# A graph network's layers: two of eight columns looked up by TensorE in every chunk, in place of two and three in turn

## What was changed

`KPE` goes from (2, 3) to (2, 2). TensorE does 100 in place of 125 look-up matmuls per pair of chunks, POOL issues 12 in place of 11 gathers, and a one-hot tile is 512 in place of 640 wide. What is found in a chunk is 2 x 192 numbers per edge row, in one PSUM bank. The list of looked-up source indices (`pe_src`) has 202 rows in place of 303, written by two in place of three transfers. The scratch tiles that lie behind the one-hots in `arena` move accordingly.

```diff
--- before.py
+++ after.py
@@ -38,10 +38,11 @@
 LAST = E - (P - 1) * T
 
 ON_ACT = 4
-KPE = (2, 3)
+KPE = (2, 2)
 KMAX = max(KPE)
 WIDE = sum(KPE) * P
 PE_COLS = CH * KMAX
+NT = -(-PE_COLS // P)
 PIECES = 4
 NJ = 25
 NJA = 20
@@ -148,7 +149,7 @@
         src_row = dst_f[0:NQ, 0:WIDE].bitcast(F16).rearrange("q (b n) -> q b n", b=2)
         dst16 = union[:, T * H:T * H + T // 2 + 1].bitcast(F16)[:, 0:T + 1]
         src_cols = sb("src_cols", [P, PE_COLS])
-        src_T = sb("src_T", [P, 3, P], F16)
+        src_T = sb("src_T", [P, NT, P], F16)
         diag4 = sb("diag4", [P, H, P])
         flat4 = diag4[0:96, :, :].rearrange("p h n -> p (h n)")
         be_rows = flat4[:, 0:L * F].rearrange("p (l f) -> p l f", l=L)
@@ -425,7 +426,7 @@
             for g in range(NG):
                 if g == NG - 1:
                     sp.wait_ge(src_T_sb, 1)
-                    for i in range(3):
+                    for i in range(NT):
                         rows = min(P, PE_COLS - i * P)
                         sp.dma_start(pe_src[i * P:i * P + rows, :], src_T[0:rows, i, :]).then_inc(pe_src_out, 16)
                 sp.wait_ge(es_sb, 2 * g + 2)
@@ -502,7 +503,7 @@
                     sp.dma_start(src_row1[:, pair % 2, d * K1 * P:(d + 1) * K1 * P], of.partition_broadcast(NQ))\
                         .then_inc(src1_in[pair % 2], 16)
 
-            sp.wait_ge(pe_src_out, 48)
+            sp.wait_ge(pe_src_out, 16 * NT)
             sp.wait_ge(bc_used, 2)
             load_cols1(0)
             load_cols1(1)
@@ -754,8 +755,8 @@
             for g in range(NG):
                 if g == NG - 1:
                     act.wait_ge(src_T_ps, 1)
-                    copy(src_T[:, 0:2, :], psum[:, 6, 0:2 * P].rearrange("p (i e) -> p i e", i=2))
-                    copy(src_T[0:PE_COLS - 2 * P, 2, :], psum[0:PE_COLS - 2 * P, 6, 2 * P:3 * P]).then_inc(src_T_sb, 1)
+                    copy(src_T[:, 0, :], psum[:, 6, 0:P])
+                    copy(src_T[0:PE_COLS - P, 1, :], psum[0:PE_COLS - P, 6, P:2 * P]).then_inc(src_T_sb, 1)
                 es_group(act, copy, g)
 
             copy(t2[:, :, F:2 * F], t1[:, :, 0:F]).then_inc(t2h_ready, 1)
```

## What the kernel has to compute

```python
for l in range(5):
    h = _leaky(x @ W1[l] + b1[l]) @ W2[l] + b2[l]
    e = _leaky(edge_attr @ We1[l] + be1[l]) @ We2[l] + be2[l]
    msg = h[src] * e * dot_scale[l]
    agg = jax.ops.segment_sum(msg, dst, num_segments=n)
    out = x + agg * res_w[l]
    x = layernorm(out) * ln_g[l] + ln_b[l]
```

## Baseline

| | us |
|---|---|
| time, median of 3 runs | 8315.59 (8283.65 to 8332.77) |
| the profiled execution | 8245.9, its span 8244.2 |
| PE busy | 5720.2 (69%) |
| PEld (weight loads, beside PE) busy | 4837.5 (59%) |
| DVE busy | 5068.4 (61%) |
| POOL busy | 4467.3 (54%) |
| ACT busy | 1731.6 (21%) |

### Profiler output for the unedited kernel

How to read it: one execution, slowest core, us unless ns; L and a number is a source line. 1 busy time by engine, 2 the same in 40 slices (tenths; PEclk the granted TensorE clock), 3 DMA queues, 4 the chain that set the end, 5 groups by cost and what they waited for, 6 DMA issues and landing times.

```text
span 8244.2 us, 120872 instructions
## 1 busy us (share of the span) xinstructions
PE 5720.2 (69%) x44915; PEld 4837.5 (59%) x44915; DVE 5068.4 (61%) x13477; ACT 1731.6 (21%) x3789; POOL 4467.3 (54%) x4429
## 2 busy tenths in 40 slices
PE   5676763445445677876777767877767877587776
PEld 4555552333334576665666656776656766576665
DVE  5665565666665566665666655666656666566665
ACT  1111113555553111111111111111111111111111
POOL 4455557666663555554555545555445555455554
PEclk9777776666766788886888877888768888788887
DMA  3233325777774223231223222232222222122222
GB/s 82 80 85 86 84 73 165 244 242 244 256 244 145 64 78 80 79 80 51 77 77 80 78 58 74 78 80 81 75 53 78 80 77 77 54 78 77 81 77 62
DMA packets 514217, 827.78 MB, mean 100 GB/s; under 512 B 115665, under 2 KB 222042, under 8 KB 500576
## 3 DMA queue, kind: packets, MB, share of 16 engines
q1 hardware_dynamic: 372656, 645.16, 23.1%
q0 software_dynamic: 140976, 174.89, 10.9%
HBM read 385.20 MB, written 434.48 MB: 99 GB/s over the span
## 4 chain that ended last, share of the span: by engine, by line
PE 57%; issue 22%; DVE 8%; another core or an unknown queue 4%; ACT 3%; DMA 2%; SPq 1%; POOL 1%; DVEq 0%; ACTq 0%; POOLq 0%
PE psum L1225 39%; PE psum L1242 7%; PE psum L1037 5%; PE psum L1024 2%; DVE arena L1563 2%; PE psum L1237 2%; ACT arena L824 2%; DVE arena L1364 1%; DMA by_lane<-attr_last 1%; DVE arena L1373 1%; POOL agg L663 1%; ACT arena L785 1%; DVE run L1352 1%; PE psum L1184 1%
## 5 line engine op out<-in xcount | busy, mean ns | idle before, releaser
L656 POOL DMA_INDIRECT gring<-tableh,src_i x2778 | 2794.0, 1006 | 2513.7 <-DVE psum L1673 1462.3
L1225 PE MATMUL psum<-penalty,arena 125*128 125x192 bf16 x25240 | 2850.6, 264 | 850.7 <-issue 839.7
L1225 PEld LDWEIGHTS psum<-penalty,arena 125*128 125x128 bf16 x25240 | 2308.4, 104 | 1218.8 <-issue 1169.7
L656 POOL DMA_INDIRECT gring<-table,src_i x1414 | 1445.6, 1022 | 971.4 <-issue 418.6
L1628 DVE TENSOR_SCALAR arena<-dst_f,node_id 125x640 bf16<-125x640 f16 x5060 | 1662.1, 381 | 0.1
L1667 DVE TENSOR_REDUCE gring<-psum 128x128 f32<-128x384 f32 x505 | 329.9, 653 | 1936.7 <-PE psum L1225 1476.1
L889 ACT COPY run<-by_lane 128x512 f32<-128x512 f32 x505 | 570.7, 1130 | 4421.4 <-DVE by_lane L1690 3756.8
L1024 PE MATMUL psum<-by_lane,mask_x 128*128 128x256 f32 x1616 | 575.0, 524 | 228.0 <-DVE arena L1364 171.3
L1242 PEld LDWEIGHTS psum<-arena 128*128 128x128 f32 x4040 | 662.6, 230 | 104.9 <-issue 80.3
L1242 PE MATMUL psum<-arena 128*128 128x128 f32 x4040 | 669.0, 314 | 62.0 <-issue 60.5
L1690 DVE TENSOR_TENSOR_SCAN by_lane<-mask_x,psum 128x256 f32<-128x256 f32 x1010 | 632.8, 666 | 0.2
(11 more groups left out here) (256 smaller groups left out, 4823.3 us busy)
## 6 DMA issues: line engine op xcount, KB each, us to landing
rows<-arena SPq DMA_DIRECT2D x101, 1296.0 KB
acts<-arena SPq DMA_DIRECT2D x505, 256.0 KB
arena<-acts SPq DMA_DIRECT2D x505, 256.0 KB
rowsg<-run SPq DMA_DIRECT2D x505, 256.0 KB
gring<-tableh,src_i POOLq DMA_INDIRECT x2778
rows<-run SPq DMA_DIRECT2D x101, 256.0 KB
dst_f<-pe_src SPq DMA_DIRECT2D x253, 93.8 KB
gring<-table,src_i POOLq DMA_INDIRECT x1414
```

The source lines that it names most:

```text
L656: pool.indirect_dma_start(ring[:, s, k, :], None, table, bass.IndirectOffsetOnAxis(ap=src_i[:, c * K + k:c * K + k + 1], axis=0))\
L1225: ins = mm(found(n)[:, m, :], hot_at(n // 2, j)[:, at:at + P], parts[:, j, :, :].rearrange("q a f -> q (a f)"), start=(j == 0), stop=(j == ...
```

## Measured

The edit hardly moved the run time (+0.4%).

The kernel before took 8270.92 us, the changed one 8306.32 us (medians of 42 runs each, taken together on the same chips): ratio 1.004, 95% interval 1.003 to 1.0051. A faster kernel by 4% was forecast; it is slower by 0.4%, with a fifth of the look-up matmuls gone.

A forecast was written before the change was run, and what follows sets the result against it. TensorE, starved of instructions during gather bursts, was taken to set the pace. Two pairs take two bursts (31 us) plus some 7 us, 19.2 us per pair; 1.6 us less times 252 pairs gives 7,950 us, range 7,500 to 8,500.

The forecast's parts named there:

- A burst of gathers starves TensorE: Message-passing layers: TensorE runs 90 matmuls in 7.6 us at a burst's start, then 13 in 6.6 us, until GpSimd goes idle.
- a shortage of instructions: TensorE in a gather burst: it was read as short of instructions while the gathers occupy the DMA path.
- With 100 matmuls the odd chunk is found early, so that the next burst follows directly: Per pair: TensorE finishes the odd chunk about when the shortage begins; the next burst follows directly, the one after is starved.
- The terms of the sum: Per pair: 25 matmuls removed, some 4 us; one gather added, 1.3 us; in all 1.6 us less, times 252 pairs.
- a floor that the pair wouldn't reach: GpSimd's floor per pair with the added gather: 15.6 us, under the forecast pair of 19.2 us.
- The 25 matmuls and the narrower one-hots: Per pair: matmuls 2.1 us at 0.084, some 4 us with starved time; one-hots about 1.9 us of VectorE.
- The starting point: Pair length before the change: 1921 look-up matmuls in 400 us make 19.2 pairs, 20.8 us each.
- A term that stayed off the path: VectorE's one-hots shrink from 640 to 512 columns, about 1.9 us less per pair, not on the path.
- The way to slower: Layers: starvation always lasts to the burst's end; a pair is 1.2 us longer, kernel about 8,600 us; chance of slower 0.26.
- the old gap of 6 us: Time added to the burst in each pair in the slower case: the present 6 us gap, kept unchanged.

## Review

### Why the prediction was wrong

The forecast was 400 us less; the kernel became 35 us slower. A pair of chunks has one burst of gathers, 11 before and 12 after, issued by GpSimd one behind the other, and a tail, the time from its last gather to the next burst's first. The forecast came in four steps.

*A burst of gathers starves TensorE.* Right in what was seen, wrong in how it was read. The forecast took it for a shortage of instructions: TensorE would run until its supply was used up, so a smaller piece of work could be finished before the shortage. Two things speak against it. With 24 matmuls less again and the 12 gathers kept, the kernel took 8178.73 us, only 1.3% less than the changed one (each against the kernel before), though in its trace at 4410 us a chunk's look-up was on record 7.9 us before VectorE could use it; work that is already recorded can't lack instructions. And in the trace after no instruction packet was moved from 4409.8 to 4430.1, while TensorE thinned out (from 4413.7) and came back (20 matmuls in 2.5 us from 4427.09). So it came back without a new packet. The DMA queues of that window (packets, MB, share of the 16 engines' time; one that carries instructions would have a row of its own):

```profile
q1 hardware_dynamic: 836, 1.18, 17.4%
q0 software_dynamic: 389, 0.40, 11.8%
```

The Trainium skill, page "Runtime: NRT & Kernel Launch", section "Instruction fetch mechanics", has an engine refill its instruction memory in 16 KiB blocks while it executes, mostly hidden; the trace agrees in the size (the page of the profile after has 5.08 MB in 310 packets on the queue q8, 16.4 KB each).

*With 100 matmuls the odd chunk is found early, so that the next burst follows directly.* This step failed. The chunk is often found early: in the trace after, the look-up's last matmuls are recorded 6.0 us into the burst that begins at 4407.65, and behind 84 of 159 unbroken bursts they were on record more than 1 us before the burst's end. But VectorE gets the result only when the burst has ended: in that pair 11.3 us after the last matmul's record and 2.3 us after the end of the last gather, and over the 84 pairs 2.1 us after it, on average. This is the hold-up. GpSimd may fill a ring place only when the chunk four before it is multiplied, so it waits for the result that its own burst holds back: burst, release, reduce, multiply, next burst. That loop sets the layer's pace. **The main cause of the outcome: the pair's time is its unbroken burst of gathers plus a tail, and the change made the burst longer by as much as it made the tail shorter.** Over the unbroken bursts of the five layers the burst went from 14.2 to 15.1 us and the tail from 6.2 to 5.2. TensorE's work counts only in the tail, and there is little of it left to save: with 24 matmuls less again the tail is 4.7 us. The added gather took back what the matmuls gave.

*The terms of the sum.* One gather was put at 1.3 us of a floor that the pair wouldn't reach; it costs its full size, and more. With 100 matmuls and 11 gathers the kernel took 7953.93 us, against 8306.32 with 12: 352 us by the medians, 1.4 us per pair (in the traces, over the five layers, 19.06 against 20.32 us, 1.3). With 125 matmuls a twelfth gather, to a spare place, took the kernel from 8259.64 to 8843.16 us, 2.3 us per pair. The 25 matmuls and the narrower one-hots, put at some 4 us of TensorE per pair, are together worth 306 us at 11 gathers (8259.64 to 7953.93), 1.2 us per pair. Saving and cost are of one size, and their sum is +0.4%. The starting point was off as well: the forecast counted 20.8 us per pair from 400 us of one layer, and the five layers of the same trace have 20.2, so 0.6 of the 1.6 us that it expected to gain per pair wasn't there. A term that stayed off the path was also too large: the one-hots went from 383 to 350 ns each, 0.8 us of VectorE per pair in place of 1.9.

*The way to slower.* The forecast named the right mechanism there (the hold-up lasts to the end of the burst, a pair is the burst plus a constant gap) and put it at 8,600 us. It took the old gap of 6 us over unchanged; with fewer matmuls the tail shrank from 6.2 to 5.2 us, and that 1 us per pair, 252 us, is most of the difference between 8,600 and 8,306. It got the smaller chance because the trace before could be read in both ways. One row would have told them apart: a pair before the change in which VectorE waits with "remote", that is, for a look-up that was already over. The trace before has 23 waits of that name in the third layer, 131.8 us together.

How far the hold-up reaches is shown by the kernel with three gathers per chunk: the same matmuls and one-hots then take 11.62 us per pair, with VectorE busy all the time. The 20.34 us of the changed kernel are 8.7 us more.

What stays open is what in the chip holds TensorE's results back during a long series of indirect DMAs. An occupied GpSimd isn't enough for it (with three gathers per chunk and memsets between them the waits stay away), and the unbroken series is needed (with a pause of about 2 us ahead of every six gathers a pair falls to 18.42 us, and the "remote" waits shrink from 316.3 to 59.6 us in a layer). The load of the DMA engines alone isn't it either: they are busy for 0.46 of the time in the second part of a burst, and 0.46 too in a pair of the kernel with three gathers per chunk, which has no hold-up. Whether it is the bytes, the descriptors or the semaphore updates of the gathers wasn't tried, nor whether the loads and stores that SyncE issues beside them take part. The rule of the Trainium skill, page "SBUF — State Buffer", section "Who interferes with whom", that TensorE and ScalarE wait on no one at the SBUF ports, doesn't help here: in these traces TensorE thins out to 14 records in 8.7 us while the gathers run, be it at those ports or elsewhere.

### What to carry to other kernels

Where GpSimd issues indirect DMAs in a long unbroken series, look at when other engines get their results: if waits end a fixed time after the last gather, the series is the path, and taking work from TensorE brings little while every gather added costs its full 1.25 us or more. Moving a column from TensorE to a gather was an even trade here. Look for a "remote" wait whose producer has long been recorded, and try a break in the series before changing the balance of the engines.

### What the runs showed of the hardware that was not expected

- Work added to GpSimd made a pair shorter, because it broke the series: with about 2 us of memsets ahead of every six gathers a pair fell from 20.34 to 18.42 us, although 3.5 us of work had been added to it.
- The hold-up needs time to begin: for the first 6.25 us of a burst TensorE had 71 matmuls on record at a granted clock of 1.00, in the next 8.7 us 14. With series of three gathers (3.6 us) it is gone but for a single "remote" wait of 13.6 us in the third layer, and 119 matmuls ran in 11.6 us.
- The granted clock follows the hold-up and doesn't cause it: TensorE thins out at 1.00 (4 matmuls on record in the 2.1 us from 4413.90), and only later does the clock fall, to a mean of 0.75 in the second part of the burst and to 0.50, which is 1.2 GHz, in the 5 us behind it.
